# Two-layer scan-gated mixture-of-experts and ternary FFN: operands laid out on the host, the two-sided scan as two long rows, double gate/up banks, a new first-stage order and unrolled expert rounds

## The diff under test

- The host hands over `x` and `fside` also with channels first, and all weights in the order in which they lie on the chip, the ternary ones transposed. The transposes of `fside`, `x` and the ternary weights on TensorE, and the round trip of `fside` through DRAM, are gone.
- The scan of a chunk lays denominator and numerator side by side in rows of 514 elements and makes one forward scan over both and one backward scan over its result (1028 elements each). The source is scaled by (1 - d)(1 + d), and the element behind each half holds d / ((1 - d)(1 + d)), so that the backward scan gives the two-sided sum. The two combining operations on VectorE are gone; the decay row is filled by ScalarE. The guards on `k` move from VectorE to GpSimd, with one operation for the layer-0 gate; the floor of 1e-8 is folded into the quotient, the factor of the output into ScalarE's copies.
- Gate and up each have two PSUM banks instead of one.
- The first stage runs the shared expert from step 4 on, with the logits computed per token in between; VectorE's gate operations stand between scans and reciprocal. The first chunks of layer 1 start in its last steps.
- The rounds of the expert loop are written out; the ternary rounding is done by ScalarE (round, then Sign into bf16) with loads issued by GpSimd.

```diff
+            def k_load(n):
+                if n >= 2:
+                    sp.wait_ge(s_num, n - 1)
+                sp.dma_start(kT[:, n % 2], f_v[n % NCH]).then_inc(s_k[n % 2], 16)
+
+            def x_load(n):
+                if n >= 2:
+                    sp.wait_ge(s_y0, n - 1)
+                sp.dma_start(tx[:, n % 2], xt_v[n]).then_inc(s_x[n % 2], 16)
+
...
-            def products(n, p, stored=None):
-
-                pool.wait_ge(s_kexp, n + 1)
-                g.tensor_tensor(out=ekv[:, p], in0=kk[:, p, 0], in1=ksb[:, p], op=ALU.mult).then_inc(s_pre, 1)
+            def guards(n):
+
+                p, l, c = n % 2, n // NCH, n % KC
+                if n < NCH + 4:
+                    pool.wait_ge(s_k[p], 16 * (n // 2 + 1))
+                else:
+                    pool.wait_ge(s_kp[p], 16 * ((n - NCH - 4) // 2 + 1))
+                if n >= 2:
+                    pool.wait_ge(s_den, n - 1)
+                    pool.wait_ge(s_euv, n - 1)
+                    pool.wait_ge(s_src, n - 1)
+                g.tensor_scalar(ex[:, p, 0], kT[:, p], 30.0, -FAR, ALU.min, ALU.max).then_inc(s_grd, 1)
+                g.tensor_scalar(ex[:, p, 1], kT[:, p], u30[:, l, c:c + 1], -FAR, ALU.min, ALU.max).then_inc(s_grd, 1)
+
+            def sources(n):
+
+                p = n % 2
+                pool.wait_ge(s_src, n + 1)
+                g.tensor_tensor(out=src[:, 1, 0:T], in0=src[:, 0, 0:T], in1=kT[:, p], op=ALU.mult).then_inc(s_pre, 1)
+                pool.wait_ge(s_exp, n + 1)
                 pool.wait_ge(s_pre, n + 1)
-                if stored:
-                    pool.wait_ge(s_kst[p], stored)
-                st.mark(g.tensor_tensor(out=ksb[:, p], in0=kk[:, p, 1], in1=ksb[:, p], op=ALU.mult))
-
-            def sums(n, p):
-
-                pool.wait_ge(s_comb, n + 1)
-                st.settle()
-                g.tensor_tensor(out=den[:, p], in0=den[:, p], in1=kk[:, p, 1], op=ALU.add).then_inc(s_dd, 1)
-                pool.wait_ge(s_dd, n + 1)
-                g.tensor_tensor(out=num[:, p], in0=num[:, p], in1=ksb[:, p], op=ALU.add).then_inc(s_nd, 1)
-
+                g.tensor_tensor(out=kT[:, p], in0=ex[:, p, 1], in1=kT[:, p], op=ALU.mult).then_inc(s_euv, 1)
+
+            def numerator(n):
+                pool.wait_ge(s_both, n + 1)
+                pool.wait_ge(s_euv, n + 1)
+                g.tensor_tensor(out=h_num, in0=h_num, in1=kT[:, n % 2], op=ALU.add).then_inc(s_num, 1)
+
+            def y0_out(n):
+                b = n // KC
+                pool.wait_ge(s_yq, n + 1)
+                pool.wait_ge(s_tx, n + 1)
+                if b >= 2:
+                    pool.wait_ge(s_u, 4 * (b - 1))
+                    pool.wait_ge(s_ytr, 4 * (b - 1))
+                g.tensor_tensor(out=y0T[:, b % 2, n % KC, :], in0=tx[:, n % 2], in1=h_num, op=ALU.mult
+                                ).then_inc(s_y0, 1)
...
+            def exps(n):
+                p, l, c = n % 2, n // NCH, n % KC
+                act.wait_ge(s_grd, 2 * n + 1)
+                a_(ex[:, p, 0], ex[:, p, 0], ACT.Exp).then_inc(s_ek, 1)
+                act.wait_ge(s_grd, 2 * n + 2)
+                a_(ex[:, p, 1], ex[:, p, 1], ACT.Exp, bias=par[:, 2 + l, c:c + 1]).then_inc(s_exp, 1)
+
+            def source(n):
+                l, b, c = n // NCH, n // KC % B, n % KC
+                act.wait_ge(s_ek, n + 1)
+                if n >= 1:
+                    act.wait_ge(s_fwd, n)
+                a_(src[:, 0, 0:T], ex[:, n % 2, 0], ACT.Copy, scale=cee[:, l * KC + c, b:b + 1]).then_inc(s_src, 1)
+
+            def decay(n):
+                l, b, c = n // NCH, n // KC % B, n % KC
+                if n >= 1:
+                    act.wait_ge(s_both, n)
+                a_(dtile[:, :, 0:T], zcol[:].unsqueeze(1).to_broadcast([P, 2, T]), ACT.Identity,
+                   bias=dec[:, l * KC + c, b:b + 1]).then_inc(s_d, 1)
+                a_(dtile[:, :, T:T + 1], zcol[:].unsqueeze(1).to_broadcast([P, 2, 1]), ACT.Identity,
+                   bias=dpc[:, l * KC + c, b:b + 1]).then_inc(s_d, 1)
+
+            def gates(n):
+                p, b = n % 2, n // KC
+                act.wait_ge(s_x[p], 16 * (n // 2 + 1))
+                a_(tx[:, p], tx[:, p], ACT.Tanh, scale=0.5).then_inc(s_th, 1)
+                act.wait_ge(s_th, n + 1)
+                a_(tx[:, p], tx[:, p], ACT.Identity, scale=osh[:, b:b + 1], bias=osh[:, b:b + 1]).then_inc(s_tx, 1)
...
+            def ternary(u):
+                a = u % 2
+                act.wait_ge(s_wr[a], 16 * (u // 2 + 1))
                 act.wait_ge(s_rms, 1)
-                act.wait_ge(s_wr[a], loads)
-                a_(wraw[:, a], wraw[:, a], ACT.Identity, scale=wq[:, j, 4:5], bias=magic[:, 0:1]
+                if u == NT:
+                    act.wait_ge(s_rtr, NCH)
+                a_(wraw[:, a], wraw[:, a], ACT.Identity, scale=wq[:, int(u < NT), 4:5], bias=magic[:, 0:1]
                    ).then_inc(s_wrnd, 1)
-
-            def unit_load(unit):
-                u, a = unit[0:2]
-                act.wait_ge(s_tern, u - 1)
-                act.dma_start(wraw[:, a], unit_rows(unit)).then_inc(s_wr[a], 16)
...
-            def scans(n, p, l, c, b):
-
-                dve.wait_ge(s_pre, n + 1)
-                if not isinstance(n, int) or n >= 1:
-                    dve.wait_ge(s_comb, n)
-                if not isinstance(n, int) or n >= 2:
-                    dve.wait_ge(s_y, n - 1)
-                if not isinstance(n, int) or n >= NCH + 2:
-                    dve.wait_ge(s_rtr, n - (NCH + 1))
-                d1 = dec[:, l, c, bass.ds(b, 1)]
-                d = d1.to_broadcast([P, T])
-                for sums_, bwd, src in ((den, bwd_d, kk[:, p, 0]), (num, bwd_n, ekv[:, p])):
-                    st.mark(v_.tensor_tensor_scan(sums_[:, p], d, src, 0.0, ALU.mult, ALU.add))
-                    st.mark(v_.tensor_tensor_scan(bwd[:, 0:T][:, ::-1], d, src[:, ::-1], 0.0,
-                                                  ALU.mult, ALU.add))
-
-                st.settle()
-                st.mark(v_.scalar_tensor_tensor(out=den[:, p], in0=bwd_d[:, 1:T + 1], scalar=d1,
-                                                in1=den[:, p], op0=ALU.mult, op1=ALU.add))
-                st.settle()
-                v_.scalar_tensor_tensor(out=num[:, p], in0=bwd_n[:, 1:T + 1], scalar=d1,
-                                        in1=num[:, p], op0=ALU.mult, op1=ALU.add).then_inc(s_comb, 1)
-
-            def ratio(n, p, l, b):
-
-                dve.wait_ge(s_dd, n + 1)
-                st.mark(v_.tensor_scalar(den[:, p], den[:, p], 1e-8, None, ALU.max))
-                st.settle()
-                st.mark(v_.reciprocal(den[:, p], den[:, p]))
-                st.settle()
-                dve.wait_ge(s_nd, n + 1)
-                o = osh[:, bass.ds(b, 1)]
-                ins = v_.scalar_tensor_tensor(out=num[:, p], in0=num[:, p], scalar=o, in1=den[:, p],
-                                              op0=ALU.mult, op1=ALU.mult)
-                if l:
-                    ins.then_inc(s_y, 1)
-                    return
-                st.mark(ins)
-                st.settle()
-                dve.wait_ge(s_tx, n + 1)
-                if b >= 2:
-                    dve.wait_ge(s_ytr, 4 * (b - 1))
-                v_.scalar_tensor_tensor(out=y0T[:, b % 2, n % KC, :], in0=tx[:, p], scalar=1.0, in1=num[:, p],
-                                        op0=ALU.add, op1=ALU.mult).then_inc(s_y, 1)
-
...
-            def tern(unit):
-
-                u, a = unit[0:2]
-                dve.wait_ge(s_wrnd, u + 1)
-                if not isinstance(u, int) or u >= 2:
-                    dve.wait_ge(s_wtr, u - 1)
-                v_.tensor_scalar(unit_tern(unit), wraw[:, a], MAGIC, 1.0, ALU.subtract, ALU.min
-                                 ).then_inc(s_tern, 1)
-
-            def w_out(unit):
-
-                u, a, loads, j, r, c = unit
-                dve.wait_ge(s_wtr, u + 1)
-                dst = w2T[:, c * 4:(c + 1) * 4, bass.ds(r * P, P)] if j else w1T[:, :, r * P:(r + 1) * P]
-                v_.tensor_scalar(dst, unit_bank(unit).rearrange("p (k t) -> p k t", k=4), -1.0, None, ALU.max
-                                 ).then_inc(s_wT, 1)
-
...
+            for k in range(NT):
+                b, c = k // 4, k % 4
+                yb = y0T[:, b % 2]
+                if c == 0:
+                    pe.wait_ge(s_y0, 4 * (b + 1))
+                if k == 0:
+                    pe.wait_ge(s_rw, 16)
+                    pe.wait_ge(s_wsh, 48)
+                if k >= 2:
+                    pe.wait_ge(s_gt, k - 1)
+                for j in range(KC):
+                    last = mm(GPS[k % 2][:, :], wsh[:, 0, j, c * P:(c + 1) * P], yb[:, j, :],
+                              start=j == 0, stop=j == KC - 1)
+                    if j == KC - 1:
+                        last.then_inc(s_g, 1)
                     if c == 0:
-
-                        pe.wait_ge(s_y, 4 * (b + 1))
-                        pe.wait_ge(s_rw, 16)
```

(170 more changed lines are left out.)

984 lines of the change are left out of this document (418 added, 566 removed).

## The computation

```python
def cond(r, k, v, w, u, time_emb):                     # k = v = fside
    tf = sigmoid(sum(time_emb, -1))
    decay = exp(-exp(w))[None, :] * (0.5 + 0.5 * tf)
    ek = exp(minimum(k, 30)); ekv = ek * v
    nf, df = scans of ekv and ek over time:  a = a * decay + ekv_t, b = b * decay + ek_t
    nb, db = the same, reversed in time
    euk = exp(minimum(u + k, 30))
    num = nf + nb - ekv + euk * v
    den = df + db - ek + euk
    return sigmoid(r) * (num / maximum(den, 1e-8)) * (0.8 + 0.2 * tf)

def moe(h):                                             # layer 0
    logits = h @ router_w; e = argmax(logits); score = sigmoid(max(logits))
    routed = (silu(hs @ gate_w[e]) * (hs @ up_w[e])) @ down_w[e],  hs = h * score
    return routed + (silu(h @ sh_gate) * (h @ sh_up)) @ sh_down

def bitffn(h):                                          # layer 1, 512 -> 2048 -> 512
    return bitlinear(gelu(bitlinear(h, w1)), w2)
    # bitlinear: activations rounded to 8 bits per token, weights to -1, 0, 1 times a scale

x = x + moe(cond(x, fside, fside, L0 w, u, cond_512))
x = x + bitffn(cond(x, fside, fside, L1 w, u, cond_512))
```

## Where the time went without the edit

| | |
|---|---|
| time, median of 3 executions | 825.32 us (824.76 to 827.15) |
| span of the profiled execution | 828.0 us |
| TensorE matmul (PE) | 664.3 us busy, 80% |
| VectorE (DVE) | 648.5 us, 78% |
| ScalarE (ACT) | 316.1 us, 38% |
| GpSimd (POOL) | 273.4 us, 33% |
| mean granted TensorE clock | 0.934 of full speed |
| chain that ended last, by engine | DVE 45%, PE 32%, DMA 10%, issue 6%, ACT 3%, POOL 2% |
| bytes read and written in HBM | 72.38 MB and 24.90 MB |

### Profiler output for the unedited kernel

One profiled execution on the slowest core, in us unless ns is written; L12 is line 12 of the kernel. 1 busy time (PEld: TensorE's weight loads), 2 busy tenths in 40 slices (PEclk: granted clock), 3 DMA queues, 4 the chain that ended last, 5 costly groups with the idle time before them and its releaser, 6 DMA issues.

```text
span 828.0 us, 8950 instructions
## 1 busy us (share of the span) xinstructions
PE 664.3 (80%) x2374; PEld 326.5 (39%) x2391; DVE 648.5 (78%) x817; ACT 316.1 (38%) x507; POOL 273.4 (33%) x221
## 2 busy tenths in 40 slices
PE   3105769989889988987967968869799937999996
PEld 2102333443334444443434534434355413445453
DVE  6999999999993232599899998898961129999993
ACT  4122323333223632332233332232232127877873
POOL 4443234353440730242432243223300066444210
PEclk9999989999999999997998879789799969999999
DMA  8636743433600435135124363451622052231111
GB/s 238 209 113 213 261 140 104 152 108 103 228 2 25 166 121 196 38 103 203 56 98 128 127 220 120 166 202 52 233 72 77 21 99 47 55 72 38 38 39 39
DMA packets 65871, 97.67 MB, mean 118 GB/s; under 512 B 7088, under 2 KB 23472, under 8 KB 65840
## 3 DMA queue, kind: packets, MB, share of 16 engines
q1 hardware_dynamic: 46656, 62.42, 22.4%
q10 hardware_dynamic: 15600, 26.49, 9.6%
q0 software_dynamic: 3584, 8.39, 4.7%
HBM read 72.38 MB, written 24.90 MB: 117 GB/s over the span
## 4 chain that ended last, share of the span: by engine, by line
DVE 45%; PE 32%; DMA 10%; issue 6%; ACT 3%; POOL 2%; ACTq 1%; DVEq 1%; POOLq 0%
PE bank L943 12%; DMA work<-slot_rows 8%; DVE den L1103 6%; PE bank L971 5%; DVE sc L1293 4%; DVE kk L1072 4%; PE bank L901 4%; DVE bwd_d L1088 3%; DVE bwd_n L1088 3%; DVE num L1087 3%; PE bank L834 3%; DVE den L1087 3%; PE bank L913 3%; PE bank L883 3%; DVE den L1092 2%
## 5 line engine op out<-in xcount | busy, mean ns | idle before, releaser
L943 PE MATMUL bank<-wexp,work 128*128 x368 | 179.9, 635 | 0.1
L486 POOL TENSOR_TENSOR den<-den,kk 128x512 f32<-128x512 f32 x32 | 43.8, 1367 | 307.2 <-DVE num L1095 307.2
L1103 DVE RECIPROCAL den<-den 128x512 f32<-128x512 f32 x32 | 107.3, 3353 | 1.1
L943 PEld LDWEIGHTS bank<-wexp,work 128*128 128x128 f32 x368 | 73.6, 206 | 85.7 <-issue 85.7
L566 ACT ACTIVATE kk<-kk 128x1024 f32<-128x1024 f32 x32 | 33.8, 1056 | 151.8 <-DVE kk L1072 151.8
L971 PE MATMUL bank<-wexp,heT 128*128 x184 | 82.8, 593 | 1.4 <-ACT xk L700 1.4
L1142 DVE SCALAR_TENSOR_TENSOR work<-work,bank 128x512 f32<-128x512 f32 x39 | 26.6, 683 | 67.5 <-ACT work L689 52.9
L913 PE MATMUL bank<-region,wexp 128*128 128x512 f32 x128 | 64.2, 648 | 11.1 <-DVE region L1181 11.1
L883 PE MATMUL bank<-region,wexp 128*128 128x512 f32 x128 | 62.0, 630 | 3.8 <-DVE work L1142 3.7
L1034 PE MATMUL bank<-region,wexp 128*128 128x512 bf16 x255 | 57.9, 379 | 8.3 <-ACT wexp L791 5.4
L901 PE MATMUL bank<-wexp,region 128*128 128x512 f32 x128 | 59.7, 610 | 3.5 <-DVE region L1181 3.1
(11 more groups left out here) (151 smaller groups left out, 1117.5 us busy)
## 6 DMA issues: line engine op xcount, KB each, us to landing
work<-in_L_ffn_w_dram SPq DMA_DIRECT2D x32, 256.0 KB, 3.9
wexp<-in_L_ffn_gate_w_dram SPq DMA_DIRECT2D x8, 1024.0 KB, 5.2
wexp<-in_L_ffn_up_w_dram SPq DMA_DIRECT2D x8, 1024.0 KB, 10.3
wexp<-in_L_ffn_down_w_dram SPq DMA_DIRECT2D x8, 1024.0 KB, 13.3
slot_rows<-work SPq DMA_DIRECT2D x24, 256.0 KB, 4.2
tx<-in_L_ffn_w_dram ACTq DMA_DIRECT2D x24, 256.0 KB, 3.6
work<-slot_rows ACTq DMA_DIRECT2D x23, 256.0 KB, 3.8
slot_out<-xk ACTq DMA_DIRECT2D x23, 256.0 KB, 2.0
```

What stands on the lines that cost most here:

```text
L943: last = mm(ps[:, :], xeT[:, p, k, :], wexp[:, bass.ds(at + (m_ * KC + k) * F, F)], start=k == 0, stop=k == KC - 1)
L1103: st.mark(v_.reciprocal(den[:, p], den[:, p]))
```

## On the chip

The kernel now needs 2.3% more time.

| | before | after |
|---|---|---|
| time, median | 826.24 us (824.76 to 829.25) | 844.47 us (843.83 to 847.38) |
| ratio to before, 95% interval | 1 | 1.0226 (1.0198 to 1.0253) |
| span of the profiled execution | 828.0 us | 842.3 us |
| PE / DVE / ACT / POOL busy | 664 / 649 / 316 / 273 us | 629 / 507 / 388 / 398 us |
| mean granted TensorE clock | 0.934 | 0.906 |

The kernel is 2.3% slower, although VectorE has 141 us less to do and TensorE 35 us less. The loss can be laid out by three marks of the two traces: the forward scan of chunk 15, and the first and the last down product of the expert loop.

A forecast was written before the change was run, and what follows sets the result against it. VectorE was taken to pace the first stage, then TensorE; VectorE's queue and tile loads to lengthen loop rounds. From 825 us, 57 before the loop and 31 in it gave 737, with a shorter tail 733; 8 times in 10 between 700 and 772.

The forecast's parts named there:

- 290 were forecast: Expert loop, 22 rounds: 31 us less than the 321 us before, at 13.2 us a round.
- The first stage falls to 11 to 12 us a step: First stage: VectorE's step falls from 14.78 us to near 11, so TensorE's about 11.5 us sets the pace.
- The forecast's 11 us: First stage: what remains of VectorE's work in a step after the combining operations, guards, clamp and one product go.
- The last scans move from 219.01 us: End of first stage: the last chunk's scans start at 190 us instead of 219.01.
- the forecast's saving up to the scans: First stage: last chunk's scans at 190 us instead of 219.01, part of about 57 us saved before the loop.
- 88 us from the last scans to the first expert's down product: Between last scans and expert loop: about 88 us instead of 116, without weight units and with earlier routing.
- 13.2 us a round in the loop: Expert loop: 13.2 us a round instead of 14.6, VectorE losing about 5 us, tile loads staying; 31 us less.
- the forecast's 10.7: Expert loop: length in us of a round bound by TensorE alone, taken from the profile before (656.07 - 645.33).
- GpSimd paces both stages at 16 us a step, and the time ends near 850 us: Strongest opposing case: GpSimd's seven operations a step and DMA issues set the pace; slower had chance 0.05.
- the 733 us: Whole kernel: predicted time, from a sum of 737 us and a little more from the loop's shorter tail.
- 190: First stage: predicted start in us of the last chunk's scans, with the first four steps free of products.

## Afterwards

### Why the prediction was wrong

**The main cause of the outcome.** The change took 141 us off VectorE and 35 us off TensorE, and gave back more than it gained as waiting. The largest part is in the expert loop, which took 333.2 us for 22 rounds, where it had taken 321.0 and 290 were forecast: TensorE waits 66.8 us there for transfers (58.5 us for expert weights, 8.3 us for tile rows). Every refill of an expert's weights, 3 MB, is released one tile too late; with the earlier release alone the loop took 312.8 us. And a refill and the next tile's rows then go out in the same microsecond, so that the rows land only with the refill; with the refill issued right behind the landing of those rows the loop took 292.9 us. With that one edit, and nothing else altered, the kernel took 805.67 us instead of 844.47, and was 2.8% faster than before the change instead of 2.3% slower. The second part is in the first stage, where the order of VectorE's and ScalarE's queues makes them wait for TensorE once a batch: with the shared expert one step later the kernel took 827.69 us. A third part, 18 us between the last batch's first product and the experts, is shown only in part.

**"The first stage falls to 11 to 12 us a step."** Wrong in two terms. (a) The sum of busy times was near: where GpSimd does not interfere, a step takes 10.3 us, as from 80.83 to 91.11. In five of the eleven steps from chunk 4 on it takes 12.8, because GpSimd and VectorE hold each other up. GpSimd's gate product (the product with the layer-0 gate, L493) takes 1.09 us alone and 3.02 us beside a scan, its second guard 0.69 and 2.55, the backward scan 2.30 and 2.72 and the addition behind it 0.69 and 1.00. The backward scan first waits 1.02 us for GpSimd's product, and VectorE's gate operation 0.73 us for ScalarE, which had waited 2.01 us for the slow guard; together these are the 2.5 us:

```profile
163.96 3.02 POOL L493 TENSOR_TENSOR region<-tx,both 128x512 f32<-128x512 f32 x1 [0.63 <-DVE both L1065]
...
232.80 1.09 POOL L493 TENSOR_TENSOR region<-tx,both 128x512 f32<-128x512 f32 x1 [2.91 <-DVE both L1065]
```

The forecast's 11 us gave the moved work no price on VectorE's side. The Trainium skill states, in "SBUF — State Buffer", section "Who interferes with whom", that a VectorE instruction with two SBUF inputs contends with a GpSimd instruction that reads SBUF, and that the contention is an exclusive lock. The trace agrees: the product that starts 0.16 us after the scan ends 0.89 us behind the scan's end. No run here took the contention away alone. (b) The forecast took averages over a batch and did not follow the queues through the step in which a batch begins. The last chunk of a batch is finished in that step's first microseconds, TensorE's first product of the batch can only start then, VectorE's list puts the gate operation before the reciprocal, and ScalarE's list puts the batch's scores, which need the logits, before the decay row of the next chunk: 21 to 24 us. That step alone ate the gain of the other three. With the shared expert moved one step, such a step took about 16 us, and the last batch's first product started 14.6 us earlier.

**"The last scans move from 219.01 us."** A misreading: those were the scans of chunk 14; chunk 15's start at 233.70 us. The row was taken as the last one because it was the last in the chain, which then passes to TensorE. So the forecast's saving up to the scans was taken against a mark that comes 14.7 us too early, and the stretch behind the scans was 101.4 us before, not 116.

**"88 us from the last scans to the first expert's down product."** It took 118.4 us. Two terms failed. The base was wrong: of the 101.4 us before, TensorE was busy for 95.4, so there was little waiting to win, and after the change it is still busy for 94.8 us, more than the whole 88. And waiting was priced at nothing: from the last batch's first product to the first down product it took 87.7 us before (247.35 to 335.05 us, TensorE busy for 82.7 at a mean clock of 0.98) and 105.9 after (busy for 86.4, at 0.90). Of the idle time after, 17.4 us are three waits in front of down products of the shared expert:

```profile
PE bank L860 <- ACT work L639: 17.4, 3, 7.1
```

ScalarE copies each down product into a single buffer (L639), and the copy waits in its turn for GpSimd's addition of the one before it. Sixteen scatters in one block and the chunks of layer 1 now stand in GpSimd's queue between these additions. With the scatters spread over four steps the experts' first down product came 5 us earlier; the share of the chunks was not tried, so the rest is open.

**"13.2 us a round in the loop."** It took 15.1 us. TensorE's own round is 11.7 us; the forecast's 10.7 was read from the last round, in which most of the transposes are gone. The step that failed is that the tile loads would stay as they were while 5 us a round of VectorE's work came off: the forecast took the refill for steady traffic and not for a dated event, and VectorE for what the loop waited for. The refill was already the pace of the loop before. An expert of two tiles took 34.15 us there. The trace of the kernel before puts 32.0 us of TensorE's waiting in the loop down to VectorE and 14.5 us to the rows, but the wait for VectorE lies in front of a wait for rows:

```profile
477.08 0.37 SPq L434 DMA_DIRECT2D wexp<-in_L_ffn_gate_w_dram  x1
...
479.46 0.38 ACTq L608 DMA_DIRECT2D work<-slot_rows  x1
...
484.97 1.11 PE L834 MATMUL bank<-ident,num 128*128 128x128 f32 x4 [4.48 <-DVE num L1107]
...
489.18 1.11 PE L834 MATMUL bank<-ident,work 128*128 128x128 f32 x4 [2.25 <-DMA work<-slot_rows]
```

The rows are there 12.0 us after the refill's issue, and from then on TensorE is never idle until the expert's last down product (511.06 us) releases the next refill: 12.0 us of landing and 21.9 us of TensorE's products are the 34.15 us but for 0.2. In the changed kernel with the refill released one tile earlier the rows land 12.2 us behind the refill although they are issued 1.4 us sooner behind it, and they land 33.6 us apart (518.97 to 552.52) although VectorE has left the chain. So what was taken from VectorE gave 0.6 us per such expert. The late release then made it 37.4 us or more, as the refill starts when it is needed and the first product behind the wait is slow. In the kernel's source the increment that starts the count of finished tiles at 1 is gone, while the table that the refills wait by stayed; the forecast did not look at when a refill is released. With the increment back alone, the loop took 312.8 us; with a quarter of the refills' bytes besides, 277.5; with the refill issued behind the rows in place of that, 292.9, near the forecast's 290, but by an edit that the change did not have.

**"GpSimd paces both stages at 16 us a step, and the time ends near 850 us."** The rival had the time but not the mechanism: ordinary steps of the first stage are 12.8 us and not 16, with 2.5 us of them due to GpSimd, and GpSimd is nearly idle in most of the loop's second half (slices at 0 to 2 tenths), where three of the five waits for weights lie. That its 850 us is near the measured 844 is luck.

With the refill behind the rows, the shared expert one step later and the scatters spread, all three together, the kernel took 783.17 us, and the loop (291.6 us) is as forecast. Of the 50 us that remain above the 733 us, 40 are in front of the loop: chunk 15's scans start at 201.4 us and not 190, and it is 116.8 us and not 88 from there to the experts. The other 10 are small differences, among them that the forecast cut stretches out of a span of 828.0 us and took them off a time of 825.

### What to carry to other kernels

When a loop of tiles is made faster, date the large prefetch first: at what instant is its buffer free, when is it needed, and which small transfer goes out beside it; a round cannot be shorter on average than that allows, and a small fetch should be issued before the burst, not with it. When the initial increments of a semaphore are taken out, every wait on it has to be shifted, those through a table or a register too: here one that was too high by one left the result right and was only slow. Where engines work in fixed queues at different periods, follow the one step in which the longer period begins; the average step does not show it.

### What the runs showed of the hardware

- During a refill the DMA engines are nearly full: from 441.5 to 450.5 us of the changed kernel with the refill released one tile earlier they are busy for 8 tenths and more and move up to 475 GB/s, while the mean over the span is 111 GB/s in the kernel after. Rows of 256 KB, issued on another queue 1 us behind the 3 MB, land after 11.2 us and not 2.8. The Trainium skill says in "DMA: Bandwidth & Descriptors", section "Queues, rings and completion order", that an engine takes turns between the queues by packets, but also that the write of the semaphore lands only after all earlier writes of that engine, across its queues. By the first alone one would expect a small transfer to be through early, which the 11.2 us do not bear out; they fit the second, but no run here singles it out as the cause.
- With no GpSimd instruction beside them, the two scans over 1028 elements and the operation behind them start 2.33 and 2.34 us apart (80.83, 83.16, 85.50 us); before, the scans over 512 elements start 1.11 to 1.14 us apart. One long scan takes as long as two short ones: long rows save next to nothing.
- After a wait of some 11 us TensorE's next gate product takes 5.97 us instead of 3.43, at a granted clock of 0.61 instead of 1.00. In the first stage after, the first products of each of the four batches, behind a gap, are slow (1.94 to 2.07 us for a pair that takes 1.10 later in the same batch).
